# First layer of a seven-product Strassen kernel: chain sums without the factor, the factor on ScalarE, and two moves in the w3 layer

## The diff under test

In the first layer Q, C22 and C21 become plain sums of full width on VectorE. The factor of w2 goes to ScalarE: one gate is made in float32, then multiplied by the factor on its way to bf16, and C22 is multiplied in place. The buffer of the scaled copy of P1 becomes that of the float32 gate. The block sums T1 to T3 for h1 are made in fewer, longer operations, by one table for both chunks. GpSimd issues three of the four loads of a refill before its gate products and the fourth between them. In the w3 layer S1 and S2 of the next group come after C12, the second chunk's input is loaded one unit later, and its block sums are made one unit later. Semaphore counts that went by halves (`doubled(n)`) go by units (`n + 1`); the lines where nothing else changes are left out below.

```diff
-H1_PARTS = ({8: (0, 2), 9: (2, 4), 10: (4, 6), 11: (6, 8), 12: (8, 10), 13: (10, 12), 14: (12, 13), 15: (13, 15),
-             16: (15, 16)},
-            {pr: (pr - 1, pr) for pr in range(1, 17)})
+H1_PARTS = {9: [(3, 0, 8)], 10: [(2, 0, 8)], 11: [(1, 0, 8)], 13: [(3, 8, 12)], 14: [(2, 8, 12)],
+            15: [(1, 8, 12), (3, 12, 15), (2, 12, 15), (1, 12, 15)], 16: [(3, 15, 16), (2, 15, 16), (1, 15, 16)]}
...
# SyncE, w3
                         load_residual(1)
-                        if c == 0:
-                            e.wait_ge(s_xnst, 16)
-                            e.dma_start(out=sl[PLACES[1, "h1"]["X"]][:, :], in_=xnd).then_inc(s_xnld, 16)
                     elif j < 3:
...
                         load_residual(j + 1)
+                        if c == 0 and j == 1:
+                            e.wait_ge(s_xnst, 16)
+                            e.dma_start(out=sl[PLACES[1, "h1"]["X"]][:, :], in_=xnd).then_inc(s_xnld, 16)
...
# GpSimd, first layer
-                    e.wait_ge(v_c22, doubled(n))
+                    q = NQ * c + p // 2
+                    if p % 2 == 1:
+                        e.wait_ge(s_pe, PE_AT["P", n, 7])
+                        load(q + 2, 2)
+                        load(q + 2, 0)
+                        e.wait_ge(s_pe, PE_AT["P", n, 3])
+                        load(q + 2, 1)
+                    e.wait_ge(v_c22, n + 1)
                     e.wait_ge(a_c12, hidden_upto(n) + 2 * pairs_upto(n))
                     for h, name in enumerate(("B12", "B22")):
                         e.tensor_tensor(opnd(c, "h1", name, p), half(gate1, h), half(c22_big, h), MUL).then_inc(g_u1, 1)
-                    e.wait_ge(v_c21, doubled(n))
+                    if p % 2 == 1:
+                        e.wait_ge(s_pe, PE_AT["P", n, 4])
+                        load(q + 2, 3)
+                    e.wait_ge(v_c21, n + 1)
...
-                    if p % 2 == 1:
-                        refill(NQ * c + p // 2)
...
# VectorE, first layer
-                e.wait_ge(a_s1s, 2 * pairs_upto(n) + outs_upto(n))
-                for h in range(2):
-                    e.scalar_tensor_tensor(half(q_big(c), h), half(D, h), scale2(pr, h), half(s1s_big(c), h),
-                                           MUL, ADD).then_inc(v_q, 1)
+                e.tensor_tensor(q_big(c), D[:, :], s1_big(c), ADD).then_inc(v_q, 1)
...
-                for h in range(2):
-                    e.scalar_tensor_tensor(half(c22_big, h), half(B, h), scale2(pr, h), half(q_big(c), h),
-                                           MUL, ADD).then_inc(v_c22, 1)
+                e.tensor_tensor(c22_big, B[:, :], q_big(c), ADD).then_inc(v_c22, 1)
...
-                for h in range(2):
-                    e.scalar_tensor_tensor(half(c21_big, h), half(B, h), scale2(pr, h), half(s1s_big(c), h),
-                                           MUL, ADD).then_inc(v_c21, 1)
+                e.tensor_tensor(c21_big, B[:, :], s1_big(c), ADD).then_inc(v_c21, 1)
...
-                if pr in H1_PARTS[c]:
-                    hidden_sums(c, *H1_PARTS[c][pr])
+                for part in H1_PARTS.get(pr, []):
+                    hidden_sums(c, *part)
...
-            def hidden_sums(c, k0, k1):
+                    for part in H1_PARTS[16]:
+                        hidden_sums(c, *part)
+
+            def hidden_sums(c, t, k0, k1):
                 e.wait_ge(g_u1, 2 * (16 * c + k1))
                 e.wait_ge(g_u0, 2 * (16 * c + k1))
...
-                t3(c, "h1", k0, k1)
-                t2(c, "h1", k0, k1, T_NO[3, c, 0, k1])
-                t1(c, "h1", k0, k1)
+                if t == 3:
...
+                    t3(c, "h1", k0, k1)
+                elif t == 2:
+                    t2(c, "h1", k0, k1, T_NO[3, c, 0, k1])
+                else:
+                    e.wait_ge(v_T[2], T_NO[2, c, 0, k1])
+                    t1(c, "h1", k0, k1)
...
# VectorE, w3
                 e.tensor_tensor(q_o, D, s1_o, ADD).then_inc(v_q, 1)
-                if q + 1 < NCH * NQ:
-                    weight_sum(q + 1, 1)
-                    weight_sum(q + 1, 2)
...
                 e.scalar_tensor_tensor(x12, D, sa, x12, MUL, ADD).then_inc(v_c12, 1)
+                if q + 1 < NCH * NQ:
+                    weight_sum(q + 1, 1)
+                    weight_sum(q + 1, 2)
...
-                if c == 0 and j == 1:
+                if c == 0 and j == 2:
                     x_sums(1)
...
# ScalarE, first layer
                 e.activation(s1_big(c), A[:, :], AF.Copy).then_inc(a_s1, 1)
+                e.wait_ge(s_pe, PE_AT["P", n, 2])
                 for h in range(2):
-                    e.activation(half(s1s_big(c), h), half(A, h), AF.Copy,
-                                 scale=s2_sb[:, 2 * pr + h: 2 * pr + h + 1]).then_inc(a_s1s, 1)
-                e.wait_ge(s_pe, PE_AT["P", n, 2])
+                    e.activation(half(gate0_f(c), h), half(A, h), AF.Silu,
+                                 scale=s1_sb[:, 2 * pr + h: 2 * pr + h + 1]).then_inc(e_c11, 1)
+
                 if n:
                     e.wait_ge(g_u0, 2 * pairs_upto(n - 1))
+                e.wait_ge(e_c11, doubled(n))
                 for h in range(2):
-                    e.activation(half(gate0, h), half(A, h), AF.Silu,
-                                 scale=s1_sb[:, 2 * pr + h: 2 * pr + h + 1]).then_inc(e_c11, 1)
+                    e.activation(half(gate0, h), half(gate0_f(c), h), AF.Copy, scale=scale2(pr, h)).then_inc(a_g0, 1)
+                e.wait_ge(v_c22, n + 1)
+                for h in range(2):
+                    e.activation(half(c22_big, h), half(c22_big, h), AF.Copy, scale=scale2(pr, h)).then_inc(a_s22, 1)
                 e.wait_ge(v_c12, n + 1)
```

More of the change, by code:

```diff
@@ L124 @@
         for _l in range(3):
-            for _k in ((8, 16) if _t == 4 else [p[1] for p in H1_PARTS[_c].values()] if _l == 0 else H23_PARTS[_t]):
+            for _k in ((8, 16) if _t == 4 else (8, 12, 15, 16) if _l == 0 else H23_PARTS[_t]):
                 _n += 1
@@ L234, in build_nc @@
         a_ln, a_exp = sem("a_ln"), sem("a_exp")
-        a_s1, a_s1s = sem("a_s1"), sem("a_s1s")
+        a_s1, a_s1s, a_g0, a_s22 = sem("a_s1"), sem("a_s1s"), sem("a_g0"), sem("a_s22")
         a_c22, a_c12, a_c21 = sem("a_c22"), sem("a_c12"), sem("a_c21")
@@ L326, in big, with gate0_f @@
             return f32(sl[PLACES[c, "h1"]["T4"]], 4096 * j, C)
+        def gate0_f(c):
+            return big(c, 1)
         def s1_big(c):
             return big(c, 0)
-        def s1s_big(c):
-            return big(c, 1)
         def u2_big(c):
@@ L388, in read_out @@
             if p == 3:
-                return v_c22, doubled(n)
-            return v_c21, doubled(n)
+                return v_c22, n + 1
+            return v_c21, n + 1
         def xbf_no(c, h, i):
@@ L488, in _ @@
                         load_residual(j + 1)
+                        if c == 0 and j == 1:
+                            e.wait_ge(s_xnst, 16)
+                            e.dma_start(out=sl[PLACES[1, "h1"]["X"]][:, :], in_=xnd).then_inc(s_xnld, 16)
                     x11, x12, x21, x22 = x_blocks(c, j)
-                    for b, t, oh, h, ready, cnt in ((0, x11, 0, 0, e_c11, doubled(n)), (3, x22, 1, 1, v_c22, doubled(n)),
-                                                    (1, x12, 0, 1, v_c12, n + 1), (2, x21, 1, 0, v_c21, doubled(n))):
+                    for b, t, oh, h, ready, cnt in ((0, x11, 0, 0, e_c11, doubled(n)), (3, x22, 1, 1, v_c22, n + 1),
+                                                    (1, x12, 0, 1, v_c12, n + 1), (2, x21, 1, 0, v_c21, n + 1)):
                         o = 4 * oh + j
@@ L609, in chain_ready @@
                     e.wait_ge(a_s1, plain_upto(n))
-                    if layer_of(n % NU) in ("w12", "w3"):
-                        e.wait_ge(a_s1s, 2 * pairs_upto(n) + outs_upto(n))
+                    if layer_of(n % NU) == "w3":
+                        e.wait_ge(a_s1s, outs_upto(n))
                 elif p == 7:
@@ L614, in chain_ready @@
                 elif p == 3:
-                    e.wait_ge(v_q, doubled(n))
+                    e.wait_ge(v_q, n + 1)
                 else:
-                    e.wait_ge(v_c22, doubled(n))
+                    e.wait_ge(v_c22, n + 1)
             def first_layer(c, pr):
@@ L826, in t4 @@
                                     opnd(c, layer, "T2", k0, k1), SUB).then_inc(v_T[4], 1)
-            def scale2(pr, h):
-                return s2_sb[:, 2 * pr + h: 2 * pr + h + 1]
             def first_layer(c, pr):
@@ L872, in first_layer @@
                     weight_sum(group_of(n) + 1, 3)
-                if pr in H1_PARTS[c]:
-                    hidden_sums(c, *H1_PARTS[c][pr])
+                for part in H1_PARTS.get(pr, []):
+                    hidden_sums(c, *part)
                 if pr == 15:
-                    hidden_sums(c, *H1_PARTS[c][16])
-            def hidden_sums(c, k0, k1):
+                    for part in H1_PARTS[16]:
+                        hidden_sums(c, *part)
```

(35 more changed lines are left out.)

## The program it belongs to

```python
x = x + block_cumsum(layernorm(x) @ W.T + bias)        # blocks of 1024 along the hidden axis
y = layernorm(x)
h = silu((y @ w1.T) * s1) * ((y @ w2.T) * s2)          # 1024 -> 4096, ternary weights
h = gelu((h @ h1.T) * sh1)                             # 4096 -> 4096
h = gelu((h @ h2.T) * sh2)                             # 4096 -> 4096
x = x + (h @ w3.T) * s3                                # 4096 -> 1024
```

## The kernel as it stood

| | |
|---|---|
| time, median of 3 runs | 2350.34 us (2347.37 to 2352.52) |
| profiled execution | 2344.49 us |
| span of its slowest core, core 0 | 2342.9 us |
| spans of the 8 cores | 2330.6 to 2342.9 us |
| granted TensorE clock | 0.992 to 0.996 of full speed on every core |
| TensorE matmul busy | 2240.8 us (96%) |
| VectorE busy | 1182.7 us (50%) |
| ScalarE busy | 454.1 us (19%) |
| GpSimd busy | 357.5 us (15%) |

### Its profile

One profiled execution on the slowest core, in us unless ns is written; L12 is line 12 of the kernel. 1 busy time (PEld: TensorE's weight loads), 2 busy tenths in 40 slices (PEclk: granted clock), 3 DMA queues, 4 the chain that ended last, 5 costly groups with the idle time before them and its releaser, 6 DMA issues.

```text
span 2342.9 us, 28789 instructions; the slowest of 8 cores (2330.6 to 2342.9 us)
## 1 busy us (share of the span) xinstructions
PE 2240.8 (96%) x10256; PEld 1002.0 (43%) x10256; DVE 1182.7 (50%) x1259; ACT 454.1 (19%) x647; POOL 357.5 (15%) x484
## 2 busy tenths in 40 slices
PE   5987889999999999999989998999999999999998
PEld 2433334444444444444434443444444444444444
DVE  7868886333334533333646898432333533333364
ACT  4543332111111111111002333111111111111100
POOL 0023442100000010000002444200010010100000
PEclk9999999999999999999999999999999999999999
DMA  7833545655648555564984433645455664554684
GB/s 235 169 65 50 104 76 99 104 99 93 110 82 174 90 99 104 91 112 81 207 184 95 88 74 72 117 81 109 94 96 108 144 120 83 106 97 91 116 192 123
DMA packets 87693, 259.95 MB, mean 111 GB/s; under 512 B 10497, under 2 KB 25857, under 8 KB 86274
## 3 DMA queue, kind: packets, MB, share of 16 engines
q0 software_dynamic: 50688, 184.57, 45.6%
q1 hardware_dynamic: 36002, 73.42, 10.8%
q10 hardware_dynamic: 864, 0.10, 0.0%
HBM read 408.00 MB, written 34.60 MB: 189 GB/s over the span
## 4 chain that ended last, share of the span: by engine, by line
PE 78%; DVE 8%; DMA 6%; issue 4%; SPq 1%; POOL 1%; ACT 1%; DVEq 0%; ACTq 0%; POOLq 0%
PE ps L677 70%; PE ps L635 6%; DMA raw<-w 2%; DMA raw<-w3w 2%; PE ps L592 1%; DVE sl L844 1%; DMA sl<-xT 1%; DVE sl L819 1%; DVE sums L778 1%; POOL sl L540 1%; DVE sl L810 1%; DMA sl<-sp 1%; SPq L414 1%; DVE tmp L859 1%; DVE sl L815 1%
## 5 line engine op out<-in xcount | busy, mean ns | idle before, releaser
L677 PE MATMUL ps<-sl,raw 128*128 128x512 bf16 x4608 | 1020.8, 380 | 13.1 <-DVE sl L1003 9.7
L677 PE MATMUL ps<-sl,sums 128*128 128x512 bf16 x3456 | 769.9, 379 | 2.2 <-DVE sums L784 1.6
L677 PEld LDWEIGHTS ps<-sl,raw 128*128 128x128 bf16 x4608 | 450.2, 98 | 560.6 <-issue 18.6
L677 PEld LDWEIGHTS ps<-sl,sums 128*128 128x128 bf16 x3456 | 337.2, 98 | 411.5 <-issue 4.5
L635 PE MATMUL ps<-sl,raw 128*128 128x512 bf16 x1024 | 239.7, 385 | 45.2 <-DVE tmp L859 19.5
L899 DVE TENSOR_TENSOR tmp<-ps,tmp 128x512 f32<-128x512 f32 x60 | 41.5, 692 | 378.5 <-PE ps L677 378.5
L635 PE MATMUL ps<-sl,sums 128*128 128x512 bf16 x768 | 178.8, 383 | 10.5 <-DVE sums L794 6.6
L506 POOL DMA_DIRECT2D raw<-h2w x128 | 67.5, 530 | 706.0 <-PE ps L677 706.0
L635 PEld LDWEIGHTS ps<-sl,raw 128*128 128x128 bf16 x1024 | 98.4, 98 | 178.3 <-issue 70.6
L506 POOL DMA_DIRECT2D raw<-h1w x128 | 67.9, 535 | 605.1 <-PE ps L677 600.7
L1205 ACT ACTIVATE sl<-ps,sh_sb 128x512 bf16<-128x512 f32 x64 | 44.0, 687 | 594.9 <-PE ps L677 594.9
(11 more groups left out here) (104 smaller groups left out, 1211.3 us busy)
## 6 DMA issues: line engine op xcount, KB each, us to landing
raw<-h1w POOLq DMA_DIRECT2D x128, 512.0 KB, 9.2
raw<-h2w POOLq DMA_DIRECT2D x128, 512.0 KB, 8.9
raw<-w POOLq DMA_DIRECT2D x64, 512.0 KB, 10.5
raw<-w3w POOLq DMA_DIRECT2D x32, 512.0 KB, 11.6
sp<-tmp SPq DMA_DIRECT2D x120, 128.0 KB, 9.2
x1d<-sl SPq DMA_DIRECT2D x16, 512.0 KB, 4.9
sl<-sp SPq DMA_DIRECT2D x8, 1024.0 KB, 8.6
sl<-sp SPq DMA_DIRECT2D x8, 896.0 KB, 11.5
```

The lines of the kernel that those rows point to most:

```text
L677: m = e.matmul(one_bank(n, p), lhs(group_of(n), p)[:, k * P:(k + 1) * P], opnd(c, layer_of(i), RHS[p], k), start=(opens and k == 0), stop= ...
```

## Expected

The prediction took TensorE as busy for most of the span, with only its waits for VectorE to win: 14 + 6 + 4 + 7 = 31 us, so 2350.34 becomes about 2319 us, between 2306 and 2337 us.

## On the chip

Faster: a run takes 0.88% less time than it did.

| | before | after |
|---|---|---|
| time, median of 4 runs | 2351.43 us (2347.37 to 2357.8) | 2328.72 us (2326.71 to 2338.59) |
| ratio | | 0.9912 (0.9885 to 0.9939) |
| spans of the 8 cores, profiled execution | 2330.6 to 2342.9 us | 2311.9 to 2337.0 us |

The change makes the kernel about 21 to 23 us faster. The profiled execution after (2338.59 us) is some 10 us above the other three; its cores 2 and 3 show a granted clock of 0.984 and the others 0.994 to 0.998, and executions more than 1.5% above the fastest of their kernel, with one die or both at a lower clock, are left out of the times and ratios here. Rows of after are of core 0 unless another is named, and stages are compared by the median of eight cores.

The account below looks back on a forecast made before the run.

Parts of the forecast that it names:

- TensorE's wait for C22 in the first layer: First layer, chain sum C22 at L859: 14 of the 19.5 us TensorE waits there would be gained.
- more should come: First layer: fewer, longer h1 block sums would bring more than the 0.38 us a unit from shorter Q and C22.
- The waits for the weight sums S3 and S4: First layer: earlier refills and less VectorE work would take 6 of 13.6 us at S3, 4 of 6.6 us at S4.
- the sum of 31 us: Whole kernel: gains of 14 at C22, 6 at S3, 4 at S4 and 7 us in w3, added.
- 7 of 9.7 us forecast on core 0: w3 layer: 7 of the 9.7 us TensorE waits behind L1003 would be gained.
- two reasons: w3: sums behind C12 have the unit's last product as slack; 2 MB input no longer competes with first weight loads.
- The way to the other side: First layer: ScalarE's queue delays GpSimd's products, C22 and C21 wait, 32 units lose about 0.5 us each: 2366 us; slower 0.06.

## Looking back

### Why the prediction held in time, and where its steps failed

The kernel went from 2351.43 to 2328.72 us. I had forecast 2319 us, 31 us less than the 2350.34 us measured then, with a range of 2306 to 2337 us: the direction and the range held, and the gain was about three quarters of the sum.

The main cause of the outcome is twofold. In the first layer the plain chain sums, without the factor on VectorE, take away VectorE's lateness: put alone into the kernel before, they made it 0.9942 of its time, with 13.3 us less in the first layer, and TensorE's wait for the chain sum C22 in chunk 2 fell from 9.9 to 0.7 us (medians of the eight cores). In w3 the order of VectorE's queue matters: with the weight sums S1 and S2 put back ahead of C22, VectorE stood 12.04 us for a weight block on one core and w3 of chunk 1 went from 89.0 to 97.7 us (95.8 us before the change). The whole change has 11.7 us less in the first layer and 8.2 us less in w3, and its other parts together added nothing to these.

The steps, one by one.

- TensorE's wait for C22 in the first layer: 14 of 19.5 us forecast, 11.3 us measured (19.5 to 8.2 us on core 0). All odd units of chunk 2 but number 11, which stands behind a long block sum, lost their wait of 1.37 us.
- That "more should come" from the block sums for h1 than from the shorter chain sums: wrong. The plain sums alone took the wait for C22 from 19.2 to 12.0 us, the whole change to 7.7 us (medians of the eight cores; on core 0 it was 19.5, 15.0 and 8.2 us, where the other moves had the larger share). In time, the plain sums alone gave 13.3 us in the first layer and the whole change 11.7 us: the moves of the block sums and of the refill together brought nothing. They are not idle, though: with the new refill and the old block sums the time was 1.0004 of that before and the first layer took 492.8 us, where the plain sums alone have 469.5 us. So the new block sums only pay for what the new refill costs.
- The waits for the weight sums S3 and S4: 6 of 13.6 us forecast for S3, nothing measured (13.7 us); 4 of 6.6 us forecast for S4, but it rose to 8.5 us. I had reasoned that earlier refills and less work on VectorE would make S3 come earlier, and in the even units it did start earlier. What failed is that its length is not fixed: S3 takes 1.21 us beside an idle GpSimd and 2.63 us when it starts inside GpSimd's products, and the change moved the two onto each other, S3 earlier and the products later by the 0.59 us of a load's issue. With the products held back until S4 was made, S3 took 1.22 us again, the wait for S3 on core 0 fell from 13.7 to 2.2 us, and the kernel took 2312.52 us, 0.9824 of the kernel before. That is below the 2319 us that I had forecast; the gain was there and the collision took it. The gain of 22.7 us is 8.3 us short of the sum of 31 us, and these two terms of 10 us together gave nothing.
- w3: 7 of 9.7 us forecast on core 0; all of it went there, and the median core gained 8.2 us. But I named two reasons and one was wrong: with the second chunk's 2 MB of input loaded early again, w3 of chunk 1 took 87.3 us against 89.0 us, with no wait for C22 on any core. With the later load core 3 waited 4.0 us for C22 in the last unit of chunk 1, behind a residual block that held VectorE for 7.46 us.
- The way to the other side, ScalarE's longer queue holding up GpSimd: the gate for C12 starts 0.15 us after C12 ends, before as after, in the units of chunk 2 that were read. ScalarE is not late there.

The Trainium skill, page "SBUF — State Buffer", section "Who interferes with whom", says that a VectorE instruction with two SBUF inputs contends with a GpSimd instruction that reads SBUF, and that whichever issues second is blocked until the first has finished; one with at most one SBUF input, outside the two-port modes, is not. Where a sum starts inside a product this case agrees on both counts: S3, with both inputs in SBUF, started 1.54 us before the products ended and took 1.42 us longer than its 1.21 us, while the 32 U2 sums of core 0, which read PSUM and SBUF, took 1.21 to 1.23 us each, one of them begun 0.16 us after the products had begun. The recorded starts do not always tell who is held: with the block sums in their old pieces, T1 of one block began 0.35 us before the products and still ended 0.29 us after them.

What stays open is what the earlier refill is worth beside the new block sums. With the loads back behind the products the ratio was 0.9936 (0.9907 to 0.9965) against 0.9912 (0.9885 to 0.9939) and the first layer took 473.1 against 471.1 us; the trace shows a smaller collision and later weights against each other. The plain sums and the order in w3 without the other moves were not run together.

### What to carry to other kernels

A VectorE sum with both inputs in SBUF has no fixed price where GpSimd reads SBUF at the same time (S3: 1.21 or 2.63 us): before moving either, lay both engines' rows over each other and see who starts inside whom. An instruction that waits for a load belongs behind every instruction of its queue that TensorE waits for and that could already run; that order gave all of the gain in w3, and moving the load that seemed to cause the wait gave none. When a change has several parts, price them alone: here one part carried the first layer, and two others only paid for each other.

### What was not expected of the hardware

A block sum of 128x512 in bf16 took 0.41 us, 1.25 us or 2.92 us, by when it started against GpSimd's products. A start 0.19 us earlier was worth 0.84 us: begun 0.01 us after the product it took 0.41 us, begun 0.20 us after it 1.25 us. The issue of one load on GpSimd's queue, 0.59 us, was part of what moved the products from ahead of S3 onto it; the rest is that S3 came earlier.
